# Two key tiles per visit in the value products of narrow self-attention

## The chip, the cores and the metric

The program runs on one core of one Trainium2 chip. The metric is the device time of one execution in microseconds (us), lower is better. The kernel before has a median of 2216.66 us over 3 runs (2215.67 to 2218.55).

## The reference, cut to what matters

Four transformer blocks, L0 to L3, run one after the other on x of shape 4 x 512 x 128 (samples x tokens x width), each with self-attention, cross-attention to 77 context tokens, and a feed-forward part. L0 and L2 have 16 heads of width 64 (called wide), L1 and L3 have 16 heads of width 8 (called narrow). The change concerns the self-attention of L1 and L3 alone:

```
sim  = einsum('bhid,bhjd->bhij', q, k) * HD ** (-0.5)      # HD = 8, i and j over 512 tokens
attn = softmax(sim, axis=-1)
out  = einsum('bhij,bhjd->bhid', attn, v)                  # the value product
```

## The kernel before, in words

Each attention is worked off in groups of four heads: 4 samples x 4 groups, so 16 groups in each of the eight attentions. The 512 keys of a self-attention are four tiles of 128 keys. One group of narrow self-attention goes through these steps:

- **max** (L1350): eight steps, each two 32-row matmuls of q against k that fill one pair of PSUM banks. DVE reduces each pair to row maxima (**reduce**, L1667). **cast**, **minus** and **parts** (DVE), **rows** (PE, L1357) and **shift8** (DVE, L1695) then put the maxima into spare rows of q.
- **scores** (L1368): eight steps, one for each key tile t and head pair p, again two 32-row matmuls into a pair of banks. ACT turns each into probabilities (**exp**, L1557) in one of eight slots of `probs`.
- **values** (L1399): four steps, one for each key tile. A step waits for the two exps of its tile and issues four f32 matmuls of 128 rows x 32 columns, one in each of the four column tiles of TensorE. They add up in one bank (the holder) over the four tiles, and over two groups: the second group of a pair goes on in the bank of the first with its value columns shifted by 16 rows.
- After the second group ACT copies the holder out (**gather**, L1565), PE spreads the softmax sums (**norm**, L1414), ACT forms reciprocals (L1571, L1575), POOL multiplies (**heads8**, L1761), PE projects (**out**, L1424) and DVE adds to x.

In the profile a values step (a "visit" of TensorE to the column tiles) is 8 MATMUL records, two for each f32 matmul; a max or scores step is 2 records.

The order of the work is not written by hand. `one_group` makes the steps with an engine, a due time (`key`), an estimated duration and the steps they need. `schedule` then plays the engines forward in estimated time and takes on each free engine the ready step with the lowest key. On PE a step that needs another tiling mode (full, 64 rows, 32 rows, columns) is charged 2 us of key (`SWITCH_KEY`) and 95 ns of time (`SWITCH_NS`); values steps get 2 us added to their key (`SOONER`). At most two max and one scores step may wait for DVE and ACT (`MOST_WAITING`). A step with banks takes them when it starts, and they come free with the step named in `frees`; a slot of `probs` comes free with the values step that reads it (L1399's semaphore, through `G.V[st.t]`). `build` writes the instructions out in the planned order, with a semaphore wait wherever a step needs one of another engine. Each engine works through its list in order, so a waiting instruction holds up everything behind it.

The due time of the values step of tile t is

```
key = t0 + L * (t + 1) / a.tiles + 1.0       # L = 12.5 us for L1s and L3s, a.tiles = 4
```

PSUM has eight banks. A max or scores step holds a pair, the holder one bank, and the other narrow steps one or two.

Of the kernel before, what the change touches and what calls it, by code (L numbers as in the profile page):

```python
# [118 lines left out]
        self.of = None  # L119


LEAD_NARROW = 18.0
LEAD_NARROW_CROSS = 10.0
LENGTH = {"L0s": 31.0, "L0c": 11.5, "L1s": 12.5, "L1c": 6.5, "L2s": 28.0, "L2c": 11.0, "L3s": 12.5, "L3c": 6.5}
# [302 lines left out]
def one_group(pl, T, G, weights, ck, sample_v):  # L427
    a, s, g, n = G.a, G.s, G.g, G.n
    L = LENGTH[a.name]
# [77 lines left out]
        value_old = heads_before(pl, G, 2)  # L507
    else:
        value_old = heads_before(pl, G, 2) if not narrow_second else None
    for t in range(a.tiles):  # L510
        key = t0 + L * (t + 1) / a.tiles + 1.0
        need = [G.probs[0, t], G.probs[1, t], G.v]
        if t == 0:
            need.append(value_old)
        own = 2 if a.wide else 1
        V = pl.add("values", "pe", key, 1780 if a.wide else 900, need, mode="col",
                   banks=own if t == 0 and not narrow_second else 0, G=G, t=t)
        V.old = value_old if t == 0 else None
        G.V.append(V)
    G.valued = G.V[-1]  # L520
    G.holder = G.V[0] if not narrow_second else pl.groups[n - 1].V[0]
    G.tallies = {}
# [352 lines left out]
def build(nc, x_in, ctx_in, cond_in, vec_in, ident_in, mod_w_in, mod_b_in, cond_w_in, kept_in,  # L875
          self0_in, cross0_in, self2_in, cross2_in, out):
    pl, order = make_plan()
    with ExitStack() as ctx:
# [333 lines left out]
        with nc.Block() as block:  # L1212
# [47 lines left out]
            def _(pe):  # L1260
                for st in order["pe"]:
# [91 lines left out]
                    elif kind == "rows":  # L1353
                        if fresh("pe", G.parts):
                            pe.wait_ge(*done(G.parts))
                        for q in range(QT):
                            last = nc.tensor.matmul(bank(st)[:, q * P:(q + 1) * P], parts[:, G.par, q, :], ident[:],  # L1357
                                                    start=True, stop=True)
                    elif kind == "scores":
                        if fresh("pe", G.shift):  # L1360
                            pe.wait_ge(*done(G.shift))
                        lo, nk = st.t * P, a.nk
                        terms = ((0, 0), (0, 1), (1, 0)) if a.wide else ((0, 0),)
                        for n, (kl, ql) in enumerate(terms):
                            for j in range(2):
                                rows = slice(64 * j, 64 * j + 64) if a.wide else \
                                    slice(64 * st.p + 32 * j, 64 * st.p + 32 * j + 32)
                                last = nc.tensor.matmul(banks[0:nk, st.bank + j, :],  # L1368
                                                        k_side(G, st.p, kl)[rows, lo:lo + nk],
                                                        q_side(G, st.p, ql)[rows, :], start=n == 0, stop=not a.wide)  # L1370
                        if a.wide:
                            for j in range(2):
                                rows = slice(64 * j, 64 * j + 64)
                                last = nc.tensor.matmul(banks[0:nk, st.bank + j, :], one_mask[rows, st.p, 0:nk],  # L1374
                                                        shift[rows, G.par, :], start=False, stop=True)
                    elif kind == "values":
                        for p in range(2):
                            if fresh("pe", G.probs[p, st.t]):
                                pe.wait_ge(*done(G.probs[p, st.t]))
                        if st.t == 0 and fresh("pe", G.v):  # L1380
                            pe.wait_ge(*done(G.v))
                        nk, to = a.nk, G.holder.bank
                        begins, ends = st.t == 0, st.t == a.tiles - 1
                        if a.wide:
                            if a.cross:
                                v = vc[:, G.v.slot, G.g * 256:(G.g + 1) * 256].rearrange("p (i c) -> p i c", c=64)
                            else:
                                v = vs[:, G.v.slot, st.t * 256:(st.t + 1) * 256].rearrange("p (i c) -> p i c", c=64)
                            for ab in range(2):
                                for i in range(4):  # L1390
                                    last = nc.tensor.matmul(banks[32 * i:32 * i + 32, to + ab, :],  # L1391
                                                            v[0:nk, i, 32 * ab:32 * ab + 32],
                                                            probs[0:nk, G.probs[i // 2, st.t].slot, i % 2, :],
                                                            start=begins, stop=ends)
                        else:
                            v = small_values(G.v)
                            second = G.g % 2
                            for i in range(4):
                                last = nc.tensor.matmul(banks[32 * i:32 * i + 32, to, :], v[0:nk, st.t, 4 * G.g + i, :],  # L1399
                                                        probs[0:nk, G.probs[i // 2, st.t].slot, i % 2, :],  # L1400
                                                        start=begins and not second, stop=ends and bool(second))
                    elif kind == "norm":
                        if a.wide:
                            for p in range(2):
                                if a.tiles > 1 and fresh("pe", G.tallies[p, a.tiles - 1]):
                                    pe.wait_ge(*done(G.tallies[p, a.tiles - 1]))
                            for i in range(4):
                                last = nc.tensor.matmul(banks[32 * i:32 * i + 32, st.bank, :], ones[0:a.nk, 0:32],  # L1408
                                                        probs[0:a.nk, G.probs[i // 2, 0].slot, i % 2, :],
                                                        start=True, stop=True)  # L1410
                        else:
                            if fresh("pe", G.gather):
                                pe.wait_ge(*done(G.gather))
                            last = nc.tensor.matmul(bank(st), dsel2[:], heads_out[:, G.m, 0, :], start=True, stop=True)  # L1414
                    elif kind == "out":
                        for x in st.pair:
                            if fresh("pe", x.heads):
                                pe.wait_ge(*done(x.heads))
                        if a.wide:
                            for n, (x, ab) in enumerate((x, ab) for x in st.pair for ab in range(2)):  # L1420
                                last = nc.tensor.matmul(bank(st), wide(a, "wo", (2 * x.g + ab) * P),  # L1421
                                                        heads_out[:, x.m, ab, :], start=n == 0, stop=n == 3)
                        else:
                            last = nc.tensor.matmul(bank(st), w(a.name + "_wo", G.g // 2 * P), heads_out[:, G.m, 0, :],  # L1424
                                                    start=True, stop=True)
                    elif kind == "up":
                        if fresh("pe", st.h):
                            pe.wait_ge(*done(st.h))
                        if fresh("pe", st.load):
                            pe.wait_ge(*done(st.load))  # L1430
                        lo = st.c * P
                        if st.layer == 1:
                            left = [w("L1w1", lo), w("L1w3", lo)]
                        elif st.layer == 2:
                            left = [w("L2ff1", FF + lo), w("L2ff1", lo)]
                        else:
                            left = [w(f"L{st.layer}ff1", lo)]
                        for b, weight in enumerate(left):
                            last = nc.tensor.matmul(banks[:, st.bank + b, :], weight, hs[:, st.s, :],  # L1439
                                                    start=True, stop=True)  # L1440
                    else:
                        if fresh("pe", st.hidden[-1]):
                            pe.wait_ge(*done(st.hidden[-1]))
                        name = {0: "L0ff2", 1: "L1w2", 2: "L2ff2", 3: "L3ff2"}[st.layer]
                        for c in range(FC):
                            last = nc.tensor.matmul(bank(st), w(name, c * P), hidden[:, c, :],  # L1446
                                                    start=c == 0, stop=c == FC - 1)
# [490 lines left out]
```

## Time and profile before

| | |
|---|---|
| median of 3 runs | 2216.66 us |
| the profiled execution, its own time | 2215.94 us |
| span of the profiled execution | 2213.9 us |
| around the span | 2.0 us |
| mean granted clock of TensorE | 0.968 |
| narrow self-attention L1, first to last values visit | about 780 to 1030 us |
| narrow self-attention L3, first to last values visit | about 1853 to 2087 us |

Engines are PE (TensorE matmuls), PEld (its weight loads), DVE (VectorE), ACT (ScalarE), POOL (GpSimd). A number like L1399 is a line of the kernel. Ends of matmuls are modelled, so the start of the next instruction tells more than a duration. A timeline row gives start, length, engine, line, operation, output and input, shape, and in brackets the idle time of the engine before it with what ended it. The granted clock is 1.00 at 2.4 GHz and 0.50 at 1.2 GHz.

### The profile page before, as it was taken

What the parts mean: (1) busy time and instruction counts of PE and PEld (TensorE: products, weight loads), DVE (VectorE), ACT (ScalarE), POOL (GpSimd) and SP (SyncE); (2) the same over time, 40 slices, a digit from 0 to 9 for tenths busy, and PEclk for the clock granted to TensorE, in tenths of its full rate; (3) what the DMA queues carried; (4) which work ended last, traced back from release to release, by engine and by line L of the source; (5) the groups of instructions that cost most, each with busy time, mean ns of one, the idle gap of its engine ahead of it and who ended that gap; (6) DMA issues with size and microseconds to landing.
All of it is one profiled execution on the core that took longest, in us unless ns stands there. A gap on an engine that the chain in (4) does not pass through costs nothing.

```text
span 2213.9 us, 34191 instructions
## 1 busy us (share of the span) xinstructions
PE 2059.3 (93%) x14330; PEld 749.1 (34%) x14330; DVE 1386.6 (63%) x1876; ACT 1220.3 (55%) x1536; POOL 645.5 (29%) x366
## 2 busy tenths in 40 slices
PE   5799999999999988889899999999999998888997
PEld 3233333333444322222333333333344442221232
DVE  2887778875867668785464544444434447887652
ACT  2344444444566577767665444444445555776685
POOL 1466667766322000000004544445520000000000
PEclk9899999999999899889999999999999999998898
DMA  6100000000100020000000000000000000000000
GB/s 168 25 1 1 1 1 1 1 1 1 40 1 2 1 55 1 1 1 1 1 15 1 1 1 1 1 1 1 1 1 1 1 1 1 1 1 1 1 6 15
DMA packets 29433, 19.74 MB, mean 9 GB/s; under 512 B 21024, under 2 KB 26720, under 8 KB 28640
## 3 DMA queue, kind: packets, MB, share of 16 engines
q1 hardware_dynamic: 29280, 17.56, 3.1%
q8 instruction: 113, 1.85, 0.3%
q14 instruction: 40, 0.33, 0.1%
HBM read 16.51 MB, written 1.05 MB: 8 GB/s over the span
## 4 chain that ended last, share of the span: by engine, by line
PE 55%; DVE 7%; ACT 6%; issue 2%; POOLq 0%; POOL 0%; DVEq 0%; ACTq 0%
PE banks L1368 8%; PE banks L1391 7%; PE banks L1350 6%; PE banks L1399 6%; DVE neg_max L1667 5%; PE banks L1287 5%; ACT probs L1557 4%; PE banks L1439 4%; PE banks L1421 4%; PE banks L1446 2%; PE banks L1275 2%; PE banks L1270 2%; PE banks L1408 2%; PE banks L1374 2%; PE banks L1330 1%
## 5 line engine op out<-in xcount | busy, mean ns | idle before, releaser
L1667 DVE TENSOR_REDUCE neg_max<-banks 128x2 f32<-128x1024 f32 (+1 forms) x640 | 711.5, 1134 | 317.5 <-PE banks L1350 316.6
L1557 ACT ACTIVATE probs<-banks 128x1024 f32<-128x1024 f32 (+1 forms) x640 | 643.9, 1022 | 418.6 <-PE banks L1374 304.8
L1757 POOL TENSOR_TENSOR probs<-probs 128x1024 f32<-128x1024 f32 x192 | 461.7, 2430 | 328.0 <-PE banks L1391 275.8
L1368 PE MATMUL banks<-qk 64*128 64x512 bf16 (+1 forms) x2048 | 313.6, 386 | 42.7 <-DVE neg_max L1667 19.6
L1350 PE MATMUL banks<-qk 64*128 64x512 bf16 (+1 forms) x2048 | 304.3, 388 | 26.2 <-DVE neg_max L1667 13.9
L1391 PE MATMUL banks<-probs,vs 128*32 128x512 f32 x2048 | 246.0, 597 | 0.5 <-ACT probs L1557 0.3
L1761 POOL TENSOR_TENSOR heads_out<-heads_out,recip 128x512 f32<-128x512 f32 x32 | 40.6, 1268 | 700.5 <-ACT recip L1575 700.5
L1747 POOL TENSOR_TENSOR rope_buf<-rope_buf 128x512 f32<-128x512 f32 (+1 forms) x104 | 129.5, 1263 | 257.4 <-DVE rope_buf L1618 257.4
L1368 PEld LDWEIGHTS banks<-qk 64*128 64x128 bf16 (+1 forms) x2048 | 86.9, 94 | 335.9 <-issue 107.0
L1350 PEld LDWEIGHTS banks<-qk 64*128 64x128 bf16 (+1 forms) x2048 | 91.3, 94 | 216.0 <-issue 51.7
L1399 PE MATMUL banks<-probs,vs 128*32 128x512 f32 x1024 | 149.5, 659 | 1.3 <-ACT probs L1557 0.9
L1605 DVE TENSOR_TENSOR rope_buf<-banks,wide_cross 128x1024 f32<-128x1024 f32 x96 | 113.8, 1218 | 39.6 <-PE banks L1287 39.1
L1287 PE MATMUL banks<-hs,wide_self 128*128 128x512 f32 x256 | 125.1, 613 | 3.0 <-ACT hs L1485 1.6
L1374 PE MATMUL banks<-shift,one_mask 64*128 64x512 bf16 (+1 forms) x640 | 121.9, 377 | 0.0
L1703 DVE TENSOR_TENSOR heads_out<-banks,recip 128x1024 f32<-128x1024 f32 x64 | 78.1, 1221 | 64.8 <-ACT recip L1575 55.2
L1571 ACT ACTIVATE recip<-banks 128x512 f32<-128x512 f32 x96 | 57.3, 597 | 104.3 <-PE banks L1408 88.8
L1636 DVE TENSOR_TENSOR qk<-rope_buf,qk 128x512 bf16<-128x512 f32 x96 | 102.3, 1079 | 14.3 <-ACT qk L1503 12.7
L1391 PEld LDWEIGHTS banks<-probs,vs 128*32 128x32 f32 x2048 | 55.8, 109 | 139.4 <-issue 130.6
L1503 ACT ACTIVATE qk<-rope_buf 128x512 bf16<-128x512 f32 x96 | 59.1, 627 | 69.4 <-POOL rope_buf L1747 68.4
L1636 DVE TENSOR_TENSOR qk<-banks,qk 128x1024 bf16<-128x1024 f32 x48 | 58.6, 1222 | 56.8 <-ACT qk L1512 56.8
L1512 ACT ACTIVATE qk<-banks 128x1024 bf16<-128x1024 f32 x48 | 49.1, 1024 | 77.3 <-PE banks L1287 77.3
L1368 PE MATMUL banks<-qk,ck 64*77 64x512 bf16 (+1 forms) x512 | 80.5, 394 | 6.6 <-DVE neg_max L1667 2.3
(160 smaller groups left out, 2383.9 us busy)
## 6 DMA issues: line engine op xcount, KB each, us to landing
wide_self<-self_in SPq DMA_DIRECT2D x2, 1536.0 KB, 7.0
wide_cross<-cross_in SPq DMA_DIRECT2D x2, 1536.0 KB, 6.4
probs<-mod_w_in SPq DMA_DIRECT2D x1, 1600.0 KB, 6.4
region<-kept_in SPq DMA_DIRECT2D x2, 768.0 KB, 4.3
xs<-x_in SPq DMA_DIRECT2D x4, 256.0 KB, 7.2
wide_cross<-kept_in SPq DMA_DIRECT2D x2, 512.0 KB, 5.3
wide_self<-self_in SPq DMA_DIRECT2D x16, 64.0 KB, 6.4
wide_cross<-cross_in SPq DMA_DIRECT2D x16, 64.0 KB, 5.9
```

Of the source, the lines that this page charges most:

```text
L1287: last = nc.tensor.matmul(banks[:, st.bank + p, :], wide(a, st.part, (2 * G.g + p) * P), src, start=True, stop=True)
L1350: last = nc.tensor.matmul(to, q_side(G, st.p, ql)[rows, q * P:(q + 1) * P], k_side(G, st.p, kl)[rows, 0:nk], start=n == 0, stop=n == len(t ...
L1368: last = nc.tensor.matmul(banks[0:nk, st.bank + j, :], k_side(G, st.p, kl)[rows, lo:lo + nk], q_side(G, st.p, ql)[rows, :], start=n == 0, ...
L1374: last = nc.tensor.matmul(banks[0:nk, st.bank + j, :], one_mask[rows, st.p, 0:nk], shift[rows, G.par, :], start=False, stop=True)
L1391: last = nc.tensor.matmul(banks[32 * i:32 * i + 32, to + ab, :], v[0:nk, i, 32 * ab:32 * ab + 32], probs[0:nk, G.probs[i // 2, st.t].slot, ...
L1399: last = nc.tensor.matmul(banks[32 * i:32 * i + 32, to, :], v[0:nk, st.t, 4 * G.g + i, :], probs[0:nk, G.probs[i // 2, st.t].slot, i % 2, ...
L1557: last = nc.scalar.activation(probs[0:a.nk, st.slot, :, :], banks[0:a.nk, st.fill.bank:st.fill.bank + 2, :], ACT.Exp, scale=a.scale)
L1605: last = nc.vector.tensor_tensor(rope_buf[:, st.r, :, :], filled.unsqueeze(1).broadcast_to([P, 2, N]), rope_table, ALU.mult)
L1636: last = nc.vector.tensor_tensor(to, src, hi, ALU.subtract)
L1667: last = nc.vector.tensor_reduce(to, src, AXIS_X, ALU.max, negate=True)
L1747: last = nc.gpsimd.tensor_tensor(rope_buf[:, st.r, 0, 0:n], rope_buf[:, st.r, 0, 0:n], rope_buf[:, st.r, 1, 0:n], ALU.add)
L1757: last = nc.gpsimd.tensor_tensor(so_far, so_far, probs[:, G.probs[st.p, st.t].slot, :, :], ALU.add)
```

## The change

In narrow self-attention a values step now covers two key tiles. It is planned with the key that the second of its tiles had, needs the four exps of both tiles, is estimated at 1780 ns instead of twice 900 ns, and issues eight matmuls in a row, four for each tile. The slots of all four exps come free with it. Wide attention and all cross-attention keep one tile per step.

```diff
+VALUES_AT_ONCE = 2
 LEAD_NARROW = 18.0
...
-    for t in range(a.tiles):
-        key = t0 + L * (t + 1) / a.tiles + 1.0
-        need = [G.probs[0, t], G.probs[1, t], G.v]
+    at_once = VALUES_AT_ONCE if not a.wide and not a.cross else 1
+    for t in range(0, a.tiles, at_once):
+        key = t0 + L * (t + at_once) / a.tiles + 1.0
+        tiles = range(t, t + at_once)
+        need = [G.probs[p, u] for u in tiles for p in range(2)] + [G.v]
         if t == 0:
             need.append(value_old)
         own = 2 if a.wide else 1
-        V = pl.add("values", "pe", key, 1780 if a.wide else 900, need, mode="col",
+        V = pl.add("values", "pe", key, 1780 if a.wide else 880 * at_once + 20, need, mode="col",
                    banks=own if t == 0 and not narrow_second else 0, G=G, t=t)
         V.old = value_old if t == 0 else None
-        G.V.append(V)
+        V.tiles = tiles
+        G.V += [V] * at_once
...
-                        for p in range(2):
-                            if fresh("pe", G.probs[p, st.t]):
-                                pe.wait_ge(*done(G.probs[p, st.t]))
+                        for t in st.tiles:
+                            for p in range(2):
+                                if fresh("pe", G.probs[p, t]):
+                                    pe.wait_ge(*done(G.probs[p, t]))
...
-                            for i in range(4):
-                                last = nc.tensor.matmul(banks[32 * i:32 * i + 32, to, :], v[0:nk, st.t, 4 * G.g + i, :],
-                                                        probs[0:nk, G.probs[i // 2, st.t].slot, i % 2, :],
-                                                        start=begins and not second, stop=ends and bool(second))
+                            for t in st.tiles:
+                                for i in range(4):
+                                    last = nc.tensor.matmul(banks[32 * i:32 * i + 32, to, :], v[0:nk, t, 4 * G.g + i, :],
+                                                            probs[0:nk, G.probs[i // 2, t].slot, i % 2, :],
+                                                            start=t == 0 and not second,
+                                                            stop=t == a.tiles - 1 and bool(second))
```

## Rows read from the trace of the kernel before

**Rows 1.** The page, its first line.

```profile
span 2213.9 us, 34191 instructions
```

**Rows 2.** Windows of the two narrow self-attentions: window and length, busy, clock, DMA.

```profile
780.00:1030.00 250.00, 216.06 (x1376) 57.50 (x1376) 186.05 (x241) 182.77 (x225) 11.42 (x9) 0.92 0.04 10
1853.00:2087.00 234.00, 203.67 (x1278) 52.92 (x1278) 179.73 (x225) 165.25 (x198) 8.87 (x7) 0.92 0.00 1
```

**Rows 3.** The page, costliest groups: busy, mean ns, idle before and releaser.

```profile
L1399 PE MATMUL banks<-probs,vs 128*32 128x512 f32 x1024 | 149.5, 659 | 1.3 <-ACT probs L1557 0.9
```

**Rows 4.** Chain of waits, shares by line, 790 to 1010 us and 1865 to 2080 us.

```profile
by line: DVE neg_max L1667 22.0%; PE banks L1399 20.1%; ACT probs L1557 10.7%; PE banks L1368 9.9%; issue 4.7%; PE banks L1424 3.9%; PE banks L1350 3.4%; PE banks L1275 2.5%; PE banks L1446 2.4%; PE banks L1270 2.4%; DVE qk L1652 1.7%; PE b
...
by line: PE banks L1399 22.1%; ACT probs L1557 15.5%; DVE neg_max L1667 13.5%; PE banks L1368 11.2%; PE banks L1350 5.0%; issue 4.0%; PE banks L1424 3.9%; PE banks L1414 2.8%; PE banks L1299 2.6%; PE banks L1309 2.4%; PE banks L1446 2.3%; P
```

**Rows 5.** Timeline of PE at full clock: a visit, and two steps without a switch.

```profile
880.08 0.39 PE L1368 MATMUL banks<-qk 32*128 32x512 bf16 x2 [0.90 <-ACT probs L1557]
880.40 1.06 PE L1399 MATMUL banks<-probs,vs 128*32 128x512 f32 x8
881.40 0.39 PE L1368 MATMUL banks<-qk 32*128 32x512 bf16 x2
...
884.87 0.39 PE L1309 MATMUL banks<-his,spread_sel 32*128 32x512 bf16 x2
885.09 0.38 PE L1309 MATMUL banks<-los,spread_sel 32*128 32x512 bf16 x2
```

**Rows 6.** Timeline of PE in wide self-attention: a visit of 16 records.

```profile
304.10 1.92 PE L1391 MATMUL banks<-probs,vs 128*32 128x512 f32 x16
305.96 0.82 PE L1368 MATMUL banks<-qk 64*128 64x512 bf16 x6
```

**Rows 7.** Timeline: a visit, the max steps behind it, DVE's wait for them.

```profile
1934.44 1.07 PE L1399 MATMUL banks<-probs,vs 128*32 128x512 f32 x8
...
1935.66 0.59 PE L1350 MATMUL banks<-qk 32*128 32x512 bf16 x4
...
1936.08 2.36 DVE L1667 TENSOR_REDUCE neg_max<-banks 128x2 f32<-128x1024 f32 x2 [0.31 <-PE banks L1350]
```

**Rows 8.** Waits, 790:985 (DVE), 1872:2070 (DVE, ACT): total us, times, longest us.

```profile
DVE neg_max L1667 <- PE banks L1350: 26.9, 19, 7.0
...
DVE neg_max L1667 <- PE banks L1350: 25.2, 29, 6.7
...
ACT probs L1557 <- PE banks L1368: 42.4, 48, 4.3
```

**Rows 9.** Timeline of PE around the first and the last fall of the clock.

```profile
883.23 1.07 PE L1399 MATMUL banks<-probs,vs 128*32 128x512 f32 x8
...
886.59 0.39 PE L1368 MATMUL banks<-qk 32*128 32x512 bf16 x2 [1.12 <-DVE neg_max L1667]
...
889.23 1.31 PE L1399 MATMUL banks<-probs,vs 128*32 128x512 f32 x8
...
892.74 1.94 PE L1399 MATMUL banks<-probs,vs 128*32 128x512 f32 x8
...
907.31 0.39 PE L1350 MATMUL banks<-qk 32*128 32x512 bf16 x2
...
2070.06 1.06 PE L1399 MATMUL banks<-probs,vs 128*32 128x512 f32 x8
...
2074.99 1.94 PE L1399 MATMUL banks<-probs,vs 128*32 128x512 f32 x8
```

**Rows 10.** Windows at either clock: exps alone (L1557, ACT), then reductions (L1667, DVE).

```profile
926.00:941.00 15.00, 7.75 (x9) 1.00 0.00 0
893.00:901.20 8.20, 4.79 (x5) 0.50 0.00 0
...
926.00:941.00 15.00, 11.70 (x10) 1.00 0.00 0
893.00:901.20 8.20, 4.57 (x4) 0.50 0.00 0
```

## The prediction

> **What bounds the kernel now.** The change touches narrow self-attention alone, so the first view is the windows of those two stages [rows 2]: 250 and 234 us of a span of 2213.9 us [rows 1]. In them PE is busy 216 and 204 us (86 and 87%), DVE 186 and 180 us (74 and 77%), ACT 183 and 165 us. No engine is full, and the mean granted clock is 0.92, so something waits for something in turn. The second view, the chain of waits over each stage [rows 4], says the same: L1399, the values visits, has 20.1 and 22.1%, DVE's reductions 22.0 and 13.5%, the exps 10.7 and 15.5%. The PE lines shown add up to 44.6 and 52.3%, so about half of what is saved on PE can reach the end. Third come the timelines, for prices [rows 5 to 7] and for the clock [rows 9]. There are 2 stages x 16 groups x 4 = 128 visits of 8 records, which is the 1024 of [rows 3]. The other attentions keep their steps.
>
> **What it removes: 64 switches into the column tiles and back.** At full clock a visit starts 0.32 us after the scores step ahead of it (880.08 to 880.40), while two steps with no switch between them start 0.22 us apart (884.87 to 885.09) [rows 5]: the switch in costs 0.10 us. The visit holds PE for 1.00 us (880.40 to 881.40). A visit of 16 records holds it for 1.86 us in the wide attention (304.10 to 305.96) [rows 6], 0.14 us less than two of 8. So each merged pair saves 0.24 us of PE, 64 x 0.24 = 15.4 us. With the chain's share of PE, 0.48, that is **-7.4 us**; the ends are 0 (all beside other work) and -15.4 us (all on the path).
>
> **What it adds: TensorE is away for 1.86 us at a stretch instead of 1.00 us.** Behind the visit in PE's list stand the max and scores steps, and DVE and ACT wait for them. The timeline shows it today: a visit at 1934.44, the next max steps at 1935.66, DVE 0.31 us idle until 1936.08 [rows 7]. DVE waited for max steps 48 times in 393 us, 52.1 us in all [rows 8]; without the two long ones (7.0 and 6.7 us, between samples) 46 waits of 0.83 us. By time those 393 us hold 393/484 x 128 = 104 of the visits (484 us for all, [rows 2]), so 0.44 of them have such a wait. A merged visit adds 0.86 us to it. A single reduction takes 1.2 us (2.36 us for two, [rows 7]) and covers 1.00 us but not 1.86 us plus the refill, so I let the share with a wait rise to 0.75, the newly exposed ones with half of the 0.86 us: 0.44 x (0.83 + 0.86) + 0.31 x 0.43 = 0.88 us for a merged visit, against 2 x 0.44 x 0.83 = 0.73 us for the two that it replaces. 64 x 0.15 = **+10 us**. The lower end is that every merged visit is covered and half the waits go: 64 x 0.44 x 0.83 = -23 us; the upper that each exposes its whole addition: 64 x 0.86 = +55 us. I stay near the low end because DVE was idle for only a quarter of the stage.
>
> **What it changes without saying so: the clock.** With a mean of 0.92 over 484 us [rows 2], PE spent about 2 x 0.08 x 484 = 77 us at 1.2 GHz. The timeline shows what came before. After the visit at 883.23 PE ran only 32-row steps (and one rows step) until 889.23; in that visit the clock fell (1.31 us instead of 1.06), the next takes 1.94 us, and a 32-row step is back at 0.39 us at 907.31. The last fall was 3.9 us after the visit of 2070.06 had ended [rows 9]. Eight falls lie in the two stages, and seven of them end a stretch of 3.4 to 5.0 us without an f32 matmul; of nine such stretches two had no fall. Today visits come 484/128 = 3.8 us apart on average, merged ones would come 7.6 us apart, so that 5.7 us lie between them, broken up by other f32 work (norm, out, layer norms, projections). I take a fall for half of the 64 intervals, 32 instead of 8, and 4 us at 1.2 GHz for each, since one merged visit takes 2 x 1.87 us there and is itself a run of f32 work: 128 us instead of 77. The price: at full clock 9 exps and 10 reductions went through in 15 us, 1.27 per us; at half clock 5 and 4 in 8.2 us, 1.10 per us [rows 10]. Half clock costs 0.13 of its time: 51 x 0.13 = **+7 us**. The ends: 0 where falls only move, and 64 falls of 4 us with nothing else hidden, (256 - 77) x 0.13 = +23 us.
>
> **Edits that I cost at nothing.** The slots of `probs`: tile 0's are held for one tile longer, but eight slots hold a whole group, and in the waits of ACT the exps stand behind scores alone, 42.4 us [rows 8], never behind L1399; without that cover each merged visit would put up to 0.86 us before an exp. The wait for four exps at once: PE now stands idle 1.3 us in all before these visits [rows 3], because they are planned late; if the plan puts a merged visit ahead of its last exp, scores and max queue behind it for up to one exp, 1.0 us. The gather behind the last visit of 16 group pairs comes 0.86 us later, 14 us at most, beside the next groups' work. The 64 fewer semaphore counts and waits are free. No DMA and nothing of SP or POOL is moved. The plan itself is remade from the first narrow step on, which can shift any later step; I allow 5 us either way.
>
> **The sum.** -7.4 + 10 + 7 = +9.6 us on the profiled execution's 2215.94 us (span 2213.9 us and 2.0 us around it), 2225.5 us. That execution was 0.7 us under the median of the runs shown, so the forecast is **2226 us**, +0.4%.
>
> **The rivals.** *The switches are what counts (faster).* If the plan places merged visits where DVE has two reductions (2.36 us) and ACT an exp in store, the addition of 0.86 us is covered, the clock is no worse, and the switches stay saved: -7.4 us, up to -15.4 us, so 2203 to 2210 us, 2209 us likeliest. It decides for this if DVE's waits for L1350 shrink. For it: visits in the trace are filled into gaps of PE; against it: a wait behind 0.44 of them already.
>
> *DVE sets the pace (no change).* In the stretch from 926 to 941 us the reductions alone fill 11.70 of 15 us [rows 10], and PE waits for DVE to give banks back. Then PE's savings lengthen its idle time and holds of 1.86 us end before DVE runs dry: within 4.4 us of 2216.7 us. The Trainium skill, page "TensorEngine Tiling (Array Packing)", section "PSUM Bottleneck", says that tiling speeds up TensorE but not the emptying of PSUM; by that rule the rival wins, and the share of DVE in the chain (22.0 and 13.5%) bears it out only in part.
>
> *The clock rival.* If the falls do not multiply, the sum is +2.6 us, no change. The Trainium skill, page "TensorE: Matmul & The Clock Gate", section "Why this matters for your kernels", asks for no long idle gaps of TensorE between bursts; by that rule no fall would be added here. The rows speak against it: within the stretch before the first fall PE was never idle longer than 1.12 us [rows 9].
>
> *Both costs near their upper ends (much slower).* Merged visits at half clock hold PE for 3.7 us, longer than DVE's and ACT's stock, so that half clock costs more than 0.13 of its time: +23 from the clock and half of +55 from the holds, less 7.4: 2259 us.
>
> **How the numbers follow.** A measurement of this kernel can tell about 0.2%, 4.4 us, from no change. The forecast, slower by 5 to 30 us, has 0.46; much slower 0.09; DVE's pace and an unchanged clock, both within 0.2%, 0.10 and 0.07; faster 0.28. So faster 0.28, same 0.17, slower 0.55. The range of 8 in 10 leaves out about a tenth on either side: 2202 us, where the switches pay in full, to 2256 us. The forecast's own range is 2221 to 2247 us.
>
> **What would show it.** Visits of 16 records that hold PE for about 1.86 us at full clock confirm the first term. More DVE idle time before L1667 after L1350, fewer waits but longer ones, confirms the second; equal or less refutes it. A mean clock under 0.92 in both stages, with falls after stretches of 32-row steps, confirms the third; at or above 0.92 it is wrong. If ACT is seen waiting for L1399 before exps, the slots were not free. A time under 2212 us makes the forecast wrong: then the holds were covered.

## The result, and the profile after

The changed kernel takes 2266.84 us (median of 4 runs, 2266.49 to 2268.38); the kernel before took 2216.16 us in the same job (4 runs, 2215.21 to 2218.55). The ratio is 1.0228, 95% interval 1.0211 to 1.0246: 50.7 us slower. The direction is the one forecast; the size lies outside the range.

The lines have moved: values L1405 (L1399 before), max L1354 (L1350), scores L1372 (L1368), reduce L1674 (L1667), exp L1564 (L1557), gather L1572 (L1565). First the page of the changed kernel: its first line and the row that answers to [rows 3].

```profile
span 2264.9 us, 34151 instructions
...
L1405 PE MATMUL banks<-probs,vs 128*32 128x512 f32 x1024 | 166.2, 780 | 1.6 <-ACT probs L1564 0.9
```

The same 1024 matmul records take 166.2 us instead of 149.5, though no shape has changed: more of them ran at half clock. The wait for four exps at once costs next to nothing: 1.6 us of idle time in all, 1.3 us before.

Windows of the two narrow self-attentions from the first values visit to the last: first two of the kernel before (columns: window and length, busy time of PE, PEld, DVE, ACT, POOL, granted clock, DMA share, GB/s), then the same of the changed kernel.

```profile
783.00:1015.00 232.00, 199.63 (x1258) 51.98 (x1252) 176.28 (x221) 169.00 (x205) 8.88 (x7) 0.92 0.03 6
1854.40:2087.00 232.60, 202.33 (x1275) 52.53 (x1274) 178.66 (x224) 163.85 (x196) 8.87 (x7) 0.92 0.00 1
```

```profile
783.00:1046.00 263.00, 221.47 (x1270) 58.20 (x1270) 179.05 (x225) 168.18 (x207) 8.85 (x7) 0.83 0.03 6
1891.00:2146.00 255.00, 210.48 (x1276) 58.05 (x1276) 178.89 (x224) 162.82 (x195) 8.87 (x7) 0.88 0.00 1
```

The work of DVE and ACT is the same to within a few us; the stages are 53.4 us longer (518.0 instead of 464.6 us), and that is the whole loss (the span has grown by 51.0 us). PE is busy 30.0 us more (431.95 instead of 401.96), with 64 switches fewer, and idle 23.4 us more. The longer busy time points to the clock: 0.92 has become 0.83 and 0.88. The longer idle time points to waits: the work comes to DVE and ACT in lumps. In the two stages the granted clock fell 9 times before and falls 29 times now, and 75.4 us at 1.2 GHz have become 152.1.

The waits of both stages in the changed kernel (total us, times, longest us), first 790 to 1016 us, then 1912 to 2125 us; they answer to [rows 8].

```profile
ACT probs L1564 <- PE banks L1372: 59.4, 45, 4.4
DVE neg_max L1674 <- PE banks L1354: 41.3, 31, 4.9
...
ACT heads_out L1572 <- PE banks L1405: 11.7, 5, 3.9
...
ACT probs L1564 <- PE banks L1372: 46.0, 47, 3.5
DVE neg_max L1674 <- PE banks L1354: 34.2, 28, 4.1
...
ACT heads_out L1572 <- PE banks L1405: 12.8, 6, 4.2
```

Of ACT in the kernel before, 790 to 985 us, then 1872 to 2070 us, beside the row in [rows 8]:

```profile
ACT probs L1557 <- PE banks L1368: 35.5, 45, 4.2
ACT heads_out L1565 <- PE banks L1399: 1.0, 2, 0.8
...
ACT heads_out L1565 <- PE banks L1399: 4.5, 6, 1.5
```

DVE waits for max steps 59 times in 439 us, 75.5 us in all (1.28 us each), where it waited 48 times in 393 us, 52.1 us in all (1.09 us each). ACT waits for scores 105.4 us in 439 us, where it waited 77.9 us in 393 us; the prediction priced DVE's waits alone. ACT never waits for L1405 before an exp, so the slots of `probs` were free.

The chain of waits over the same two stretches, against [rows 4]:

```profile
by line: PE banks L1405 29.1%; DVE neg_max L1674 18.7%; ACT probs L1564 10.2%; PE banks L1372 8.9%; PE banks L1354 5.3%; PE banks L1421 3.0%; issue 2.9%; PE banks L1431 2.7%; PE banks L1453 2.4%; PE banks L1274 1.9%; PE banks L1279 1.7%; PE
...
by line: PE banks L1405 29.6%; DVE neg_max L1674 20.2%; ACT probs L1564 8.6%; PE banks L1372 8.6%; PE banks L1354 5.6%; PE banks L1431 3.5%; PE banks L1303 3.3%; PE banks L1421 3.2%; issue 3.0%; DVE qk L1702 1.8%; PE banks L1313 1.8%; PE ba
```

The visits L1405 have gone from 20.1 and 22.1% of the chain to 29.1 and 29.6%. The timeline shows what one does. At full clock (answers to [rows 5] and [rows 7]), and on to the next fall of the clock:

```profile
1970.29 1.92 PE L1405 MATMUL banks<-probs,vs 128*32 128x512 f32 x16 [0.53 <-ACT probs L1564]
...
1972.15 0.39 PE L1372 MATMUL banks<-qk 32*128 32x512 bf16 x2
...
1972.79 3.49 DVE L1674 TENSOR_REDUCE neg_max<-banks 128x2 f32<-128x1024 f32 x3 [1.31 <-PE banks L1354]
...
1975.17 0.39 PE L1372 MATMUL banks<-qk 32*128 32x512 bf16 x2 [0.70 <-ACT probs L1564]
...
1976.34 0.61 PE L1372 MATMUL banks<-qk 32*128 32x512 bf16 x2 [0.74 <-DVE neg_max L1674]
...
1976.88 3.27 PE L1405 MATMUL banks<-probs,vs 128*32 128x512 f32 x16
```

The visit of 16 records holds PE for 1.86 us (1970.29 to 1972.15), and DVE stands 1.31 us where it stood 0.31 us in [rows 7]. Then come only 32-row steps; the last of them already takes 0.61 us instead of 0.39, so the clock has fallen, with no gap of PE over 0.74 us between. The next visit starts at half clock. One that runs at half clock nearly from end to end:

```profile
1943.84 3.64 PE L1405 MATMUL banks<-probs,vs 128*32 128x512 f32 x16
...
1947.42 0.61 PE L1372 MATMUL banks<-qk 32*128 32x512 bf16 x2
...
1948.07 1.02 ACT L1564 ACTIVATE probs<-banks 128x1024 f32<-128x1024 f32 x1 [3.46 <-PE banks L1372]
1948.11 1.22 DVE L1674 TENSOR_REDUCE neg_max<-banks 128x2 f32<-128x1024 f32 x1 [2.33 <-PE banks L1354]
```

PE is away for 3.58 us, and both other engines run dry, ACT for 3.46 and DVE for 2.33 us. The two costs of the prediction meet here.

### The profile page after: what moved, and what is told of

Read it like the earlier page. It is cut to its first block, busy times and chain, and to the rows that moved or that the text cites. A ratio compares the mean times of both kernels' runs of the same rounds, so it can differ in the third digit from the quotient of the medians.

```text
span 2264.9 us, 34151 instructions
## 1 busy us (share of the span) xinstructions
PE 2091.3 (92%) x14330; PEld 761.4 (34%) x14330; DVE 1386.9 (61%) x1876; ACT 1221.1 (54%) x1536; POOL 645.5 (28%) x366
## 4 chain that ended last, share of the span: by engine, by line
PE 57%; DVE 8%; ACT 5%; issue 1%; DVEq 0%; ACTq 0%
PE banks L1405 8%; PE banks L1372 8%; PE banks L1396 7%; PE banks L1354 6%; DVE neg_max L1674 5%; PE banks L1291 4%; PE banks L1446 4%; PE banks L1428 3%; ACT probs L1564 3%; PE banks L1453 2%; PE banks L1274 2%; PE banks L1415 2%; PE banks L1279 2%; PE banks L1378 2%; PE banks L1421 1%; PE banks L1334 1%
## 5 line engine op out<-in xcount | busy, mean ns | idle before, releaser
L1674 DVE TENSOR_REDUCE neg_max<-banks 128x2 f32<-128x1024 f32 (+1 forms) x640 | 711.1, 1134 | 339.4 <-PE banks L1354 338.4
L1564 ACT ACTIVATE probs<-banks 128x1024 f32<-128x1024 f32 (+1 forms) x640 | 644.1, 1023 | 454.5 <-PE banks L1378 304.5
L1372 PE MATMUL banks<-qk 64*128 64x512 bf16 (+1 forms) x2048 | 316.5, 388 | 67.9 <-ACT probs L1564 38.7
L1354 PE MATMUL banks<-qk 64*128 64x512 bf16 (+1 forms) x2048 | 306.1, 390 | 25.2 <-DVE neg_max L1674 15.9
L1396 PE MATMUL banks<-probs,vs 128*32 128x512 f32 x2048 | 246.0, 597 | 0.5 <-ACT probs L1564 0.3
L1372 PEld LDWEIGHTS banks<-qk 64*128 64x128 bf16 (+1 forms) x2048 | 87.3, 94 | 348.6 <-issue 117.4
L1405 PE MATMUL banks<-probs,vs 128*32 128x512 f32 x1024 | 166.2, 780 | 1.6 <-ACT probs L1564 0.9
L1354 PEld LDWEIGHTS banks<-qk 64*128 64x128 bf16 (+1 forms) x2048 | 91.1, 94 | 200.6 <-issue 48.8
L1510 ACT ACTIVATE qk<-rope_buf 128x512 bf16<-128x512 f32 x96 | 59.1, 627 | 68.9 <-POOL rope_buf L1754 67.8
L1519 ACT ACTIVATE qk<-banks 128x1024 bf16<-128x1024 f32 x48 | 49.2, 1024 | 78.0 <-PE banks L1291 77.9
L1372 PE MATMUL banks<-qk,ck 64*77 64x512 bf16 (+1 forms) x512 | 80.0, 392 | 11.3 <-ACT probs L1564 2.8
```

The source lines that it names most:

```text
L1354: last = nc.tensor.matmul(to, q_side(G, st.p, ql)[rows, q * P:(q + 1) * P], k_side(G, st.p, kl)[rows, 0:nk], start=n == 0, stop=n == len(t ...
L1372: last = nc.tensor.matmul(banks[0:nk, st.bank + j, :], k_side(G, st.p, kl)[rows, lo:lo + nk], q_side(G, st.p, ql)[rows, :], start=n == 0, ...
L1564: last = nc.scalar.activation(probs[0:a.nk, st.slot, :, :], banks[0:a.nk, st.fill.bank:st.fill.bank + 2, :], ACT.Exp, scale=a.scale)
L1674: last = nc.vector.tensor_reduce(to, src, AXIS_X, ALU.max, negate=True)
```

## The experiments

Each difference below is against the median of the kernel before in the same job (2216.2 to 2218.0 us).

**1 and 2. Merging without a new plan; the new due times without merging.** The first moves the first visit of each pair down PE's finished list, right ahead of the second. The second keeps one tile per visit and gives tiles 0 and 2 the due time of the tile behind them.

```diff
     order = schedule(pl)
+    order["pe"] = merge_values(order["pe"])
...
-        key = t0 + L * (t + 1) / a.tiles + 1.0
+        last_of = t + 1 if a.wide or a.cross else 2 * (t // 2) + 2
+        key = t0 + L * last_of / a.tiles + 1.0
```

> The order of the kernel before, with the first visit of each two moved down PE's list to stand right ahead of the second; nothing else is planned anew. Theory (the merging itself, by the clock and the longer absence of TensorE): most of the loss of 50.7 us is here too, 2245 to 2275 us, with 20 or more falls of the clock in the two stages. Rival (the remade plan and its due times): 2205 to 2226 us, within 10 us of the kernel before, and about 8 to 15 falls.

> One key tile per visit, but the visit of tile 0 gets the due time of tile 1 and that of tile 2 the one of tile 3, and the plan is remade: the change's due times without its merged visits. Theory (merging): within 10 us of the kernel before, 2206 to 2226 us, about 8 to 12 falls. Rival (due times and remade plan): 2240 to 2270 us.

Measured: 2283.78 us (ratio 1.0285, 1.0237 to 1.0333) and 2233.45 us (1.0061, 1.0041 to 1.0081), the first a little over the range of its theory, the second between its two expectations. Merging in the old order loses 65.8 us, more than the change itself, so the loss needs no new plan (the first visit of each pair does come later there, too). The late due times lose 15.4 us with visits as short as before, three times what the prediction allowed for the plan. They lose it elsewhere than the change does: their two stages, 782.7 to 1022.1 and 1874.4 to 2095.3 us from the first visit to the last, are together no longer than before.

**3 and 4. Less and more of the merging.** In the third kernel, with the plan of the changed kernel, visits give up their first tile as a visit of its own as soon as its exps are planned to have ended (not the first visit of a pair of groups). 21 longer visits are left, and 12 of them hold three tiles, as a tile that was split off can come right behind a merged visit: so the edit shortens most visits and lengthens some. The fourth takes four tiles at a time.

```diff
+    order["pe"] = split_values(order["pe"])
...
-VALUES_AT_ONCE = 2
+VALUES_AT_ONCE = 4
```

> The plan of the changed kernel, but three of four merged visits give up their first tile, which is issued as a visit of its own as soon as the plan has its two exps ended (where the bank is already held). Theory (merging): about three quarters of the loss come back, 2225 to 2240 us, the mean clock of the two stages goes back to 0.90 or more. Rival (the remade plan): 2258 to 2275 us, since the rest of the order stays.

> One visit per group, of all four key tiles. Theory (merging, by clock and absence): worse again, 2300 to 2360 us, the mean clock of the two stages under 0.80. Rival (a plan that happened to be bad at two): anything from 2230 to 2290 us, with no order by the size of the visit. By the switches alone it would be 7 us faster than the changed kernel, 2260 us.

Measured: 2259.0 us (1.0175, 1.0151 to 1.0198), in the range of the rival, the remade plan, and 2301.59 us (1.037, 1.035 to 1.039), as the theory has it. The time of the third would speak for the plan; its trace says more. One of its visits of three tiles, then its windows of the two narrow stages, from the first values visit to the last, and of the cross-attention and feed-forward behind either:

```profile
1920.64 2.78 PE L1431 MATMUL banks<-probs,vs 128*32 128x512 f32 x24
```

```profile
785.50:1028.00 242.50, 202.36 (x1266) 53.42 (x1262) 178.39 (x225) 168.09 (x206) 8.84 (x7) 0.90 0.03 6
1881.50:2128.00 246.50, 200.23 (x1268) 54.24 (x1272) 179.18 (x224) 162.48 (x194) 8.85 (x7) 0.92 0.00 1
1028.00:1300.00 272.00, 261.80 (x1558) 96.64 (x1560) 133.13 (x198) 150.18 (x191) 64.96 (x32) 0.92 0.01 4
2128.00:2259.00 131.00, 115.01 (x630) 40.34 (x622) 50.42 (x105) 85.53 (x114) 11.39 (x9) 0.84 0.02 9
```

The two stages are 489.0 us long, 29 us less than in the changed kernel, and most of their clock is back. But the span is only 5.3 us shorter (2259.6 against 2264.9 us). Behind the stages the clock is 0.92 and 0.84 here, 0.95 and 0.96 in the changed kernel (1046 to 1300 and 2146 to 2264 us), and the mean clock of the whole execution is 0.955 against 0.952: little half clock went away, and little time. So shorter visits give back about half of what the stages lost; why most of it is lost again behind them, whether by the clock there or by the order that the changed plan leaves, stays open.

**5 to 8. More work for TensorE, to hold the clock.** All max and scores matmuls of narrow self-attention are issued twice into the same bank (the last one counts), in the kernel before, the changed one, and kernels 1 and 2.

```diff
+    for _ in range(1 if a.wide or a.cross else 2):
         last = nc.tensor.matmul(...)
```

> The kernel before, with every max and scores matmul of narrow self-attention issued twice into the same banks (the second overwrites the first with the same numbers), so that TensorE has more to do between visits; the plan is unchanged. Theory (the clock sets much of the stage; from four executions of one kernel, 2269.0 us at a mean clock of 0.956 and 2293.6 us at 0.943, 24.6 us for some 59 us at half clock, 0.4 us for each): the clock of the two stages goes to 0.97 or more and the time, in spite of the added matmuls, to 2190 to 2215 us. Rival (half clock is cheap, 0.13): 2220 to 2250 us by the added work.

> The changed kernel with the same doubling. Theory (clock): the gap to the kernel before with doubling shrinks from 50 us to 15 to 25 us, what the due times and the longer absence cost without the clock: 2210 to 2240 us. Rival (longer absence of TensorE): the gap stays at 45 us or more, 2250 to 2295 us.

> Merged visits in the order of the kernel before, with the doubling. Theory (clock): 2205 to 2240 us, 10 to 25 us over the kernel before with doubling. Rival (longer absence): 2255 to 2300 us.

> One tile per visit with the late due times and the remade plan, with the doubling. If the late due times cost something by themselves, it lies 8 to 18 us over the kernel before with doubling; if the 15 us of the run without doubling came from where the clock happened to fall, within 5 us of it.

Measured: 2248.89 (1.013, 1.0102 to 1.0157), 2297.83 (1.0361, 1.0325 to 1.0397), 2312.62 (1.041, 1.0376 to 1.0444) and 2263.44 us (1.0197, 1.0171 to 1.0222). The fifth missed its theory: it has almost no half clock left in the stages (6.8 us) and is 31 us slower, as the repeats cost more than the clock gave. The sixth and the seventh missed it, too; both are a little over the range of their rival, the longer absence, and the eighth lies where its first expectation has it. The gaps from the fifth to the sixth (49 us), seventh (63.7 us) and eighth (14.6 us) are nearly those of the kernels without repeats. That doesn't rule out the clock, since in the changed kernel the repeats don't hold it: the sixth has 105.8 us at half clock in the stages, 99 us more than the fifth.

**9. Longer visits, as often as before.** One-tile visits stay in their places; those of tiles 1 and 3 repeat the tile before, so that they have 16 records. Tiles 0 and 2 count twice in the result, and a slot is held one visit longer. This adds work as well as length.

```diff
-                            for i in range(4):
+                            for t in (st.t - 1, st.t) if st.t % 2 else (st.t,):
+                                for i in range(4):
```

> One visit per key tile at its old place, and the visits of tiles 1 and 3 repeat the four matmuls of the tile before, so that they are merged visits of 16 records: the long absence of TensorE with f32 work as often as before (tiles 0 and 2 count twice in numerator and sum; a slot is kept for one visit longer). 64 x 0.86 us of TensorE are added. By the trace of the changed kernel the loss is 20 us of more time at half clock and 25 us of a lower pace at either clock. Theory (both): the half clock goes under 40 us in the two stages, and 2235 to 2255 us are left by the absence alone. Rival (clock alone): 2205 to 2225 us. Rival (absence alone): 2260 us or more.

Measured: 2265.2 us (1.0222, 1.0202 to 1.0242), in the range of the rival by which the absence alone decides. Its windows of the two stages:

```profile
783.00:1042.00 259.00, 225.19 (x1512) 57.46 (x1512) 178.65 (x221) 169.45 (x205) 8.90 (x7) 0.92 0.03 6
1881.00:2128.00 247.00, 212.03 (x1518) 57.23 (x1516) 180.10 (x222) 162.94 (x195) 8.88 (x7) 0.98 0.00 1
```

The clock is no worse than before, and 64 long visits cost 48.3 us. What the visits add is 64 x 0.86 = 55 us of PE, and nearly all of it is on the path.

**10 and 11. Repeats only where the plan leaves TensorE without f32 work for long.** Max and scores matmuls are issued three times in 55 of 512 steps of the kernel before, and in 152 of the changed kernel.

```diff
+        if st.kind in ("max", "scores"):
+            if not st.a.wide and not st.a.cross and st.start - since > 2000.0:
+                st.repeat = 3
+        elif st.kind not in ("spread", "rows"):
+            since = st.end
```

> The kernel before, with the max and scores matmuls issued three times where the plan has had no f32 matmul for over 2 us (55 of 512 steps), to hold the clock at little added work. Theory (half clock costs 0.32 of its time, as the paces of 1.07 and 0.73 exps and reductions per us in the kernel before say): half clock falls from 76 to under 25 us in the two stages, and the time by 8 to 18 us, to 2199 to 2209 us. Rival (0.13): 2210 to 2218 us. If a low pace makes the clock fall, and not the other way round: no gain, or a loss by the added matmuls, 2216 to 2225 us.

> The changed kernel with the same repeats (152 of 512 steps). Theory: half clock falls from 152 to under 70 us in the two stages and 15 to 25 us come back, 2242 to 2252 us; the rest of the loss stays, since the visits are as long. Rival (absence alone): no gain, 2262 to 2280 us.

Measured: 2206.32 us (0.9952, 0.9927 to 0.9978) and 2274.39 us (1.026, 1.0238 to 1.0282). The tenth came as its theory had it and beats both kernels, by 10.6 us against the one before, with some of the steps done three times; the eleventh missed its own and lies in the range of the rival. The tenth's windows of the two stages, and two of its steps that are repeated:

```profile
782.00:1008.00 226.00, 194.18 (x1356) 53.05 (x1348) 177.44 (x223) 170.14 (x206) 8.90 (x7) 0.98 0.03 5
1850.00:2078.00 228.00, 198.32 (x1334) 53.68 (x1338) 179.38 (x223) 164.23 (x197) 8.87 (x7) 0.98 0.00 1
```

```profile
793.90 0.82 PE L1359 MATMUL banks<-qk 32*128 32x512 bf16 x6 [1.32 <-DVE neg_max L1677]
794.56 0.81 PE L1378 MATMUL banks<-qk 32*128 32x512 bf16 x6
```

The repeats add PE work, 0.66 us from start to start instead of the 0.22 us of [rows 5], and yet PE is busy 9.5 us less (392.5 against 402.0 us), since the clock stands at 0.98 instead of 0.92. In the changed kernel half clock in the stages goes from 152 to 106 us, which doesn't pay for three times as many repeats.

**12. Earlier due times for merged visits.**

```diff
-        key = t0 + L * (t + at_once) / a.tiles + 1.0
+        key = t0 + L * (t + 1) / a.tiles + 1.0
```

> The changed kernel, its merged visits planned with the due time that the first of their two tiles had (3.1 us earlier in the plan's time); nothing else. Later due times alone cost 15 us with visits of one tile. If they are a part of the loss here too, about that much comes back: 2245 to 2258 us. If the loss lies in the length of the visits and the clock, the time stays where it is, since a merged visit must wait for its last exps anyway: 2262 to 2272 us. If the visits now stand ahead of their last exps and hold scores and max steps back, it is slower: 2275 to 2300 us, with TensorE waiting for exps at the values line.

Measured: 2305.19 us (1.0399, 1.0377 to 1.0421), slower than all three expectations. TensorE does not wait at the visits:

```profile
L1405 PE MATMUL banks<-probs,vs 128*32 128x512 f32 x1024 | 174.4, 816 | 1.9 <-ACT probs L1564 1.2
```

The stages have some 200 us at half clock, in 34 falls. So these earlier due times don't get the loss back, they add to it.

**What half clock costs.** The executions of one program differ a little in their granted clock, and their times go with it: 31 of the kernel before run from 2208.15 us at a mean of 0.974 to 2223.98 us at 0.965 (one to 2224.19 us at 0.967), 4 of the first experiment from 2268.98 us at 0.956 to 2293.55 us at 0.943. With two levels, the time at half clock is 2 x (1 - clock) x span. Over 81 executions of 13 programs (the kernel before and the twelve experiments), each against its own program's mean, one us more at half clock goes with 0.38 us more of time (standard error 0.02). It is a slope between runs of the same instructions and not an intervention, but two interventions agree. The fifth and the tenth kernel took away nearly the same half clock (63 and 62 us) with 512 and 110 repeats of a step, 113 and 24 us of TensorE: if a us of repeats has one price in both, +31.1 and -10.6 us give 0.47 for it and 0.35 for a us at half clock. At 0.38 each kernel's difference falls into a part for the clock (of the whole execution, by medians) and a rest:

| kernel | difference, us | half clock, us against before | x 0.38 | rest |
|---|---|---|---|---|
| changed | +50.7 | +75 | +28.7 | +22 |
| 1 merged in place | +65.8 | +91 | +35 | +31 |
| 2 late due times | +15.4 | +17 | +6 | +9 |
| 3 most visits split | +41.0 | +61 | +23 | +18 |
| 4 four tiles | +83.6 | +176 | +67 | +17 |
| 5 all repeated | +31.1 | -63 | -24 | +55 |
| 6 changed, all repeated | +80.1 | +40 | +15 | +65 |
| 7 merged in place, all repeated | +94.8 | +41 | +15 | +79 |
| 8 late due times, all repeated | +45.7 | -36 | -13 | +59 |
| 9 long second visit | +48.3 | -6 | -2 | +51 |
| 10 repeats in 55 steps | -10.6 | -62 | -24 | +13 |
| 11 changed, repeats in 152 steps | +57.5 | +33 | +13 | +45 |
| 12 early due times | +89.0 | +135 | +51 | +38 |

The rests price PE's work. Repeats come in pieces of 0.22 us: 512 in the fifth kernel, 113 us of work for 55 us of time (0.49); 110 in the tenth, 24 us for 13 (0.54). The ninth adds the same kind of work in lumps of 0.86 us: 55 us for 51 (0.92). So here a us of TensorE spread thin costs about half, and a us that prolongs an absence costs nearly all. From that, holding it longer is worth 64 x 0.86 x (0.92 - 0.5) = 23 us. This is an estimate: it takes a visit of its own to cost as little as the repeats in short pieces, which no run shows.

The split of the loss is less certain than the loss. Without repeats the change costs 29 us by the clock and a rest of 22; with all steps repeated (the sixth row less the fifth) 39 and 10.

## Why the prediction was right in direction and short in size

*The switches, -7.4 us.* A merged visit holds PE for 1.86 us, as read from [rows 6]. The gain can't be seen by itself, as no kernel takes only the switches away, but its share of 0.48 was taken from the chain, and the repeats measured 0.49 and 0.54 for PE work in short pieces. About -7 us stands as an estimate.

*The absence, +10 us: mis-sized.* Of the signs to look for, longer waits and more idle time of DVE came: 0.17 us for each us of the stretches instead of 0.13 (75.5/439 and 52.1/393). Fewer waits did not come. The rest of 22 us in the table and the 7 us of saved switches give 29 us for everything that isn't clock, or 17 us by the kernels with all steps repeated. The ninth kernel gives an estimate of 23 us for the length of the visits. The late due times, a rest of 9 us in the second kernel, would fit the remainder in size, but they cost their time outside the stages, and the twelfth kernel didn't get it back; their share in the changed kernel stays open. The step that failed is the cover: I let one reduction of 1.2 us cover most visits and charged the newly exposed ones half of 0.86 us. The value found lies inside the ends I gave, -23 to +55; the reason for staying near the low one, that DVE was idle a quarter of the stage, was wrong, since idle time in other places doesn't cover a stop here.

*The clock, +7 us: mis-sized, beyond its upper end of +23.* The mechanism is the one forecast, falls after stretches of 32-row steps. By the modelled ends, 28 of the 29 falls come in a stretch of 2.1 to 5.8 us without an f32 matmul, or in the first 0.8 us of f32 work behind it. That their number is near the 32 forecast is in part luck: only 18 of these stretches begin behind a values visit, and those were the ones that I counted. (The kernel before has nine falls, not eight: I had missed one at 797.8 us.) Both factors of the price were low. The time at half clock rose by 77 us, not 51, as a fall lasted 5.2 us on average and not 4. And a us of it costs 0.38 us, not 0.13. The 0.13 came from 15 and 8.2 us of one stage [rows 10], which were not typical: over the whole of both stages before, exps and reductions add up to 467.2 us of busy time in the 389.6 us at full clock (1.20 for each us) and to 59.1 us in the 75.4 us at half clock (0.78), which is 0.35 of it less. A merged visit there stops both other engines, as shown at 1943.84 us. The rule cited for the clock rival (the Trainium skill, page "TensorE: Matmul & The Clock Gate", section "Why this matters for your kernels": no long idle gaps) is not borne out here as a sufficient one: the fall before 1976.88 us came with no gap over 0.74 us, none of those 28 stretches has a gap over 1.32 us, and the falls rose from 9 to 29. The measurement decides.

*The edits costed at nothing.* The slots were free, and the wait for four exps is 1.6 us in all. The gather waits longer, 24.5 us instead of the 5.5 us that ACT waited before (its only such waits in the stretches of [rows 8]); that is 19 us more, where I allowed 14 at most, and how much of it is on the path isn't shown. The plan remade was allowed 5 us; late due times alone measured 15.4 us, of which 6 go to the clock by the table.

*The rivals.* "The switches count" and "DVE sets the pace" fall: DVE is less busy per us than before, and waits more. "An unchanged clock" falls with 0.92 to 0.83 and 0.88. What happened is the one called both costs near their upper ends, 2259 us, which had 0.09: the clock went beyond its upper end, and the holds reached about half of theirs. With the middle term as the remainder the sum is -7 + 29 + 29 = +51 us; that it comes out is therefore no evidence of its own. What the runs show apart from it is that each of the two costs is real: the ninth kernel loses 48.3 us to longer visits, with 55 us of work added, while the clock is no worse, and the tenth gains 10.6 us by the clock with the visits as they were.

## What to carry to other kernels

Before you merge visits to save switches, ask whether the engines that wait behind the longer visit have that much work in store; here they did not. Price the added length of an absence at nearly its full time, and the saved pieces at the engine's share of the chain. Where the profile shows falls of the clock, look first at what the change does to the stretches that they end, and take the price of half clock from all stretches of either level, or from many executions of one program, not from two short windows. A few repeated matmuls in such stretches can be worth more than the work they add (2216.88 to 2206.32 us here), but the same in many steps is not (2248.89 us).

## What the runs showed of the hardware that was not expected

- Executions of one program differ in granted clock, and their times follow it: 0.943 to 0.956 and 2293.55 to 2268.98 us in the first experiment.
- Time at half clock can move to a later stage: the third kernel gave the narrow stages back most of their clock (0.90 and 0.92 after 0.83 and 0.88), while behind them it had 0.92 and 0.84, where the changed kernel has 0.95 and 0.96.
- Adding work made TensorE less busy: 392.5 us in the tenth kernel's two stages against 402.0 us before.
